# A graph layer on one core: messages dealt over more half tiles, the store of sums and the first u moved later

## The chip, the cores and the metric

One NeuronCore of a Trainium2 chip runs the whole program. The metric is the time of one execution in device microseconds (us), the median of the runs made.

## The reference, cut to what matters

Two graph layers over N = 1250 nodes with D = 1024 features, each followed by a layer norm of x + layer(x). All is float32. The first layer is a relational one with a gate, over E = 20000 edges of 8 types:

```
out = x @ root + bias
for r in range(8):
    mask = (edge_type == r)
    sums = segment_sum(x[src] * mask[:, None], dst)
    mean = sums / maximum(segment_sum(mask, dst), 1)[:, None]
    out = out + mean @ weight[r]
u = out
z = concatenate([u, x]) @ w_gate + b_gate
h = tanh(u) * z + x * (1 - z)
```

The second is a graph convolution: h = x @ W, messages h[src] * norm summed by destination, plus the self loops and a bias, then relu.

## The kernel before

**The tiling.** The nodes are NT = 10 tiles of 128 rows; D is KT = 8 blocks of 128, and every product is made by halves of 512 columns. x is turned once and split into a high and a low part, each weight likewise, and a product is three matmuls (high by high, high by low, low by high). Instead of averaging first, the kernel computes y = x @ weight[r] for every type and half, 16 units of 10 tiles, and after them 4 more units (root and the x part of the gate, two halves each). `gemm` (L789) makes one tile of a unit in two half tiles of 12 matmuls. Half tiles are counted by one number, the step: 20 for a unit, STEPS_GEMM = 400 for all, and from 400 to STEPS_ALL = 420 follow the 20 tiles of `gate_upper` (L885), the product of the upper half of u's columns with the gate's weights.

**The messages.** Each edge needs its row of y, scaled, summed into its destination. The edges are sorted by destination early on into NPAIR = 92 pairs of tiles of 128 edges. This is done twice, once for each half of the columns: the first run after the y of the first 8 units is stored, the second after the other 8. For each pair POOL gathers two tiles of rows from y by index (L700, slots of WORK and RAW), ACT scales the first (`scale_row`, L1124), DVE adds the second (`msg_sum`, L1557 and L1559), ACT makes the high part (`msg_high`, L1130), DVE the low part (`msg_low`, L1564), PE multiplies by the one-hot matrix (`message_pair`, L812 and L813), and DVE adds PE's bank into the sums U in WORK (`msg_add`, L1571), three pairs later than `msg_sum`. There are SLOTS = 4 slots of each kind.

**What sets the order.** Every engine's order is written out by hand. A table, made by `spread`, deals the 92 pairs evenly over a range of steps, RUN0_FROM to RUN0_TO (229 to 313) and RUN1_FROM to RUN1_TO (324 to 408), so over 84 half tiles each, 8 of which hold two pairs. PE does the pairs behind the half tile of their step, ACT and DVE do them LEAD = 2 steps ahead, among their own work for the tiles (`evac` L1095 and `w_high` L1088 on ACT, `w_low` L1324 on DVE).

**Between the runs.** POOL waits for all sums of the first run, stores them to agg in HBM (L707), waits until that has landed, and loads the bias into the first tile of U (`bias_into_sums`, L685). DVE waits for the store too, adds an offset to the indices (L1660), and copies the bias over the other nine tiles of U (`start_sums`, L1635). POOL's second gathers wait for the 16 units of y to be stored and for DVE's new indices.

**The tail.** After the second run DVE makes u for the first node tile (`make_u`, L1672 and L1673) from the stored half of the sums, the half in U and the root product that SP loads into ROOT (`load_root` L514, `load_u` L518); PE turns its upper half (`turn_u`, L933) before step TURN0_STEP = 412, and that of the second tile before TURN1_STEP = 416; ACT splits it (`u_high`, L1218) and takes the tanh (`tanh_u`, L1224); DVE makes the low part (`u_low`, L1683). Until step 420 ACT also takes the tiles of `gate_upper` (`take_upper` L1153, store L1158); each waits until the store two before it has landed. Then come, on PE, the lower gate products (`gate`, L951) of tiles 0 to 2 and the turning of the first normed x (`turn_x1`, L960); on DVE `make_u(2)`, the gate's bias for two tiles (L1705, L1706), L1720, eight low parts of the next weights (L1677), `make_z(0)` (L1713), `u_low(2)`, and `blend(0)` with its norm (to L1697). The release of USUM, which one u after the other passes through, is by u_turned and tanh_done.

## Time and profile before

| what | us |
|---|---|
| median of 3 runs | 1675.14 |
| lowest, highest | 1673.42, 1677.86 |
| the profiled execution's own time | 1668.23 |
| its span, first to last instruction | 1666.4 |
| PE busy, of the span | 1616.6 (97%) |
| DVE, POOL, ACT busy | 1120.9, 710.1, 681.3 |

The span leaves out 1.8 us of the execution's own time. Starts in the trace are us from the span's start. Matmuls are pipelined, so that a "busy" PE says little of its pace: how far one matmul starts behind the last, and what a stretch of known matmuls takes, says more. "<-issue" names a wait for nothing that the profile shows, "<-remote" one whose releaser it can't name.

### The profile page before, as it was taken

The numbers are of one execution on the slowest core, as the hardware profiler recorded it, in microseconds if no ns is written. First come the engines' busy times: TensorE is split into PE (matmuls) and PEld (weight loads), VectorE is DVE, ScalarE is ACT, GpSimd is POOL, SyncE is SP. The second block draws the span as 40 slices with busy tenths as digits, with TensorE's granted clock in tenths as the row PEclk, the third lists the DMA queues.
The fourth block names the chain that finished last, engine by engine and source line by source line (L and its number), as shares of the span: only waits on it lengthen the run. The fifth ranks groups of instructions, "written<-read, shape, count | busy, mean of one in ns | idle before, by whom it ended". The sixth has DMA issues, their size and how long they took to land.

```text
span 1666.4 us, 23836 instructions
## 1 busy us (share of the span) xinstructions
PE 1616.6 (97%) x7947; PEld 1307.5 (78%) x7947; DVE 1120.9 (67%) x1885; ACT 681.3 (41%) x1239; POOL 710.1 (43%) x649
## 2 busy tenths in 40 slices
PE   8999999999999999999999999999999998999997
PEld 7888888888877777787787778778787787788886
DVE  4856556565366666567777776578787858676586
ACT  3211121111278888645554553445455553222100
POOL 1001777777500000056766662677677604322000
PEclk9999999999999999999999999999999999999999
DMA  6323444344312112367776774777677885756743
GB/s 231 111 83 101 109 119 130 103 132 111 100 57 76 63 65 70 131 213 214 215 215 198 225 208 150 212 230 209 205 218 244 291 279 186 263 208 207 274 161 114
DMA packets 122124, 280.34 MB, mean 168 GB/s; under 512 B 23142, under 2 KB 24406, under 8 KB 121872
## 3 DMA queue, kind: packets, MB, share of 16 engines
q0 software_dynamic: 38256, 104.17, 22.2%
q1 hardware_dynamic: 46912, 98.19, 18.8%
q10 hardware_dynamic: 36832, 76.44, 12.2%
q8 instruction: 65, 1.06, 0.3%
q14 instruction: 59, 0.48, 0.1%
HBM read 209.97 MB, written 83.10 MB: 176 GB/s over the span
## 4 chain that ended last, share of the span: by engine, by line
PE 89%; DVE 3%; ACT 2%; issue 2%; DMA 2%; POOL 1%; ACTq 0%; DVEq 0%; SPq 0%; POOLq 0%
PE PG L789 64%; PE PG L978 6%; PE PG L1045 5%; PE PM L812 3%; PE PM L801 3%; PE PM L813 3%; PE PG L885 2%; PE PG L951 2%; DMA y<-STAGE 1%; PE PM L847 1%; ACT TALLY L1143 1%; PE PM L830 1%; ACT SRCFAR L1115 0%; PE PM L771 0%; PE PM L960 0%
## 5 line engine op out<-in xcount | busy, mean ns | idle before, releaser
L789 PE MATMUL PG<-WHI,XHI 128*128 128x512 f32 x1600 | 637.2, 398 | 7.8 <-issue 4.5
L789 PE MATMUL PG<-WHI,XLO 128*128 128x512 f32 x1600 | 627.3, 392 | 5.1 <-issue 4.9
L789 PE MATMUL PG<-WLO,XHI 128*128 128x512 f32 x1600 | 626.6, 392 | 2.7 <-issue 2.6
L789 PEld LDWEIGHTS PG<-WHI,XHI 128*128 128x128 f32 x1600 | 302.6, 189 | 76.7 <-issue 8.9
L789 PEld LDWEIGHTS PG<-WHI,XLO 128*128 128x128 f32 x1600 | 302.0, 189 | 71.5 <-issue 7.8
L789 PEld LDWEIGHTS PG<-WLO,XHI 128*128 128x128 f32 x1600 | 302.5, 189 | 63.6 <-issue 3.7
L1095 ACT ACTIVATE STAGE<-PG 128x512 f32<-128x512 f32 x200 | 118.8, 594 | 461.0 <-PE PG L789 393.6
L1324 DVE TENSOR_TENSOR WLO<-WRAW,WHI 128x512 fp32r<-128x512 f32 x176 | 121.6, 692 | 232.9 <-ACT WHI L1088 187.2
L700 POOL DMA_INDIRECT WORK<-y,REC x184 | 203.9, 1108 | 103.6 <-issue 56.1
L700 POOL DMA_INDIRECT RAW<-y,REC x184 | 205.7, 1118 | 84.9 <-issue 49.0
L661 POOL DMA_INDIRECT records<-RREC,IDX x160 | 210.3, 1314 | 61.0 <-issue 43.7
L1571 DVE TENSOR_TENSOR WORK<-WORK,PM 128x512 f32 x184 | 125.2, 680 | 58.9 <-remote 32.2
L1550 DVE TENSOR_TENSOR WORK<-WORK,TALLY 128x1280 int16 x92 | 75.8, 824 | 56.4 <-ACT TALLY L1143 53.7
L1088 ACT ACTIVATE WHI<-WRAW 128x512 fp32r<-128x512 f32 x176 | 109.5, 624 | 5.9 <-ACT STAGE L1095 3.6
L682 POOL DMA_DIRECT2D edge_count<-WORK x1 | 0.6, 647 | 245.6 <-DVE WORK L1550 245.6
L740 POOL TENSOR_TENSOR RSTD<-VAR,MINUS_HALF 128x1 f32<-128x1 f32 x20 | 11.0, 552 | 187.7 <-DVE VAR L1695 187.7
L1130 ACT ACTIVATE SPHI<-RAW 128x512 fp32r<-128x512 f32 x92 | 57.9, 630 | 69.7 <-DVE RAW L1557 48.0
L1124 ACT ACTIVATE WORK<-WORK,REC 128x512 f32<-128x512 f32 x92 | 65.9, 717 | 42.9 <-DMA WORK<-y,REC 32.7
L1130 ACT ACTIVATE SPHI<-WORK 128x512 fp32r<-128x512 f32 x92 | 57.8, 628 | 60.1 <-DVE WORK L1557 38.3
L812 PE MATMUL PM<-SPHI,ONEHOT 128*128 128x512 f32 x184 | 73.7, 400 | 7.7 <-issue 7.6
L1143 ACT ACTIVATE TALLY<-PM 128x640 int32<-128x640 f32 x92 | 64.9, 706 | 38.6 <-PE PM L801 35.9
L1124 ACT ACTIVATE RAW<-RAW,REC 128x512 f32<-128x512 f32 x92 | 66.0, 717 | 33.1 <-DMA RAW<-y,REC 20.2
(266 smaller groups left out, 2312.6 us busy)
## 6 DMA issues: line engine op xcount, KB each, us to landing
y<-STAGE ACTq DMA_DIRECT2D x220, 256.0 KB
WRAW<-in_L_gnn_weight_dram SPq DMA_DIRECT2D x128, 256.0 KB
EDGE_ROWS<-edge_rows POOLq DMA_DIRECT2D x10, 1000.0 KB
WRAW<-in_L_gnn_w_gate_dram SPq DMA_DIRECT2D x32, 256.0 KB
WORK<-y SPq DMA_DIRECT2D x15, 512.0 KB, 4.8
WORK<-x SPq DMA_DIRECT2D x10, 512.0 KB, 4.7
WORK<-in_x_dram SPq DMA_DIRECT2D x9, 512.0 KB, 3.7
XROWS<-in_x_dram SPq DMA_DIRECT2D x9, 512.0 KB
```

The lines of the kernel that those rows point to most:

```text
L661: pool.indirect_dma_start(out=rec_d, out_offset=bass.IndirectOffsetOnAxis(ap=IDX[0:EPART, b, j:j + 1], axis=0), in_=RREC[0:EPART, b, j, :] ...
L700: pool.indirect_dma_start(out=raw[tile % (2 * SLOTS)], out_offset=None, in_=y_d[0:(run + 1) * YROWS, :], in_offset=bass.IndirectOffsetOnAx ...
L789: last = pe.matmul(PG[:, bank, :], lhs[:, k, t * P:(t + 1) * P], rhs[:, j % 2, k, :], start=(k == 0 and n == 0), stop=(k == KT - 1 and n = ...
L812: pe.matmul(PM[:, slot, :], ONEHOT[:, slot, :], sp_hi[:, slot, :], start=True, stop=False)
L978: last = pe.matmul(PG[:, h_bank(t) + h, :], lhs[:, k * P:(k + 1) * P], rhs[:, k, h * HW:(h + 1) * HW], start=(m == 0 and n == 0), stop=(m ...
L1045: last = pe.matmul(PG[:, 2 * b + h, :], c_hi[:, s * P:(s + 1) * P], part[:, h * HW:(h + 1) * HW], start=(s == order[0] and n == 0), stop=( ...
L1088: nc.scalar.activation(high[:, k, :], raw[:, k, :], ACT.Copy).then_inc(w_hi, 1)
L1095: nc.scalar.activation(STAGE[:, b, :], PG[:, jt % 4, :], ACT.Copy).then_inc(evac_done, 1)
L1124: nc.scalar.activation(raw[2 * slot], raw[2 * slot], ACT.Copy, scale=REC[:, 2 * pair, 1:2].bitcast(F32)).then_inc(row_scaled, 1)
L1130: nc.scalar.activation(sp_hi[:, slot, :], raw[2 * slot + 1], ACT.Copy).then_inc(msg_hi, 1)
L1324: V.tensor_tensor(low[:, k, :], raw[:, k, :], high[:, k, :].bitcast(F32), ALU.subtract).then_inc(w_split, 1)
L1571: V.tensor_tensor(acc, acc, PM[:, n % SLOTS, :], ALU.add).then_inc(pair_added, 1)
```

## The change

The messages of the first run are dealt over steps 229 to 317 (88 half tiles, 4 of which hold two pairs) and those of the second over 324 to 413 (89, with 3). The first u is turned before step 417 instead of 412, and the second after step 420 instead of before 416; PE makes the second half of the first lower gate product before it turns the third u. DVE no longer waits for the store of sums before it changes the indices at step 321. POOL issues the first 8 gathers of the second run, then waits for the store of the sums, then loads the bias; DVE copies the bias over U behind `msg_sum` of the fourth pair. SP's loads for the first u stand at its 8th turn instead of its 6th.

```diff
--- before.py
+++ after.py
@@ -71,10 +71,10 @@
 SORT_TILES = PLACE_TILE + PLACE_TILES * CHUNKS
 SETUP_STEP = 148
 COUNT_FROM, COUNT_TO = 151, 217
-RUN0_FROM, RUN0_TO = 229, 313
-RUN1_FROM, RUN1_TO = 324, 408
-TURN0_STEP, TURN1_STEP = 412, 416
-SUMS0_STEP, SUMS1_STEP = 219, 321
+RUN0_FROM, RUN0_TO = 229, 317
+RUN1_FROM, RUN1_TO = 324, 413
+TURN0_STEP = 417
+SUMS0_STEP, ROWS1_STEP = 219, 321
 LEAD = 2
 STEPS_GEMM = SUBSTEPS * (UNITS_Y + 4) // 2
 STEPS_ALL = STEPS_GEMM + 2 * NT
@@ -560,12 +560,11 @@
                 sp.wait_ge(upper_done, 2 * (t - 2))
                 if t < KT:
                     load_gate_slice(1, t)
-                if t == 5:
+                if t == 7:
                     sp.wait_ge(msg_split, 2 * NPAIR - 2)
                     load_root(0)
                     sp.wait_ge(msg_split, 2 * NPAIR - 1)
                     sp.dma_start(USUM[:, 0:HW], agg_d[0:P, :]).then_inc(sums0_in, 16)
-                if t == 7:
                     load_u(1)
             load_u(2)
             sp.wait_ge(u0_summed, NT)
@@ -694,6 +693,9 @@
                 pool.wait_ge(rows_free, run + 1)
 
                 for tile in range(ETILES):
+                    if run == 1 and tile == 2 * SLOTS:
+                        pool.wait_ge(agg_out, 16)
+                        bias_into_sums(1)
                     pair = tile // 2 + run * NPAIR
                     after(pool, msg_split if tile % 2 else pair_summed, pair - (SLOTS - 1))
                     pool.sem_inc(passed_pool, 1)
@@ -705,8 +707,6 @@
                 if run == 0:
                     pool.wait_ge(pair_added, NPAIR)
                     pool.dma_start(agg_d[0:NPAD, :].rearrange("(g p) n -> p g n", p=P), U).then_inc(agg_out, 16)
-                    pool.wait_ge(agg_out, 16)
-                    bias_into_sums(1)
 
 
             def load_gcn(h, c):
@@ -981,12 +981,11 @@
                     last.then_inc(h_done, 1)
 
             turn_u(0)
-            steps(TURN0_STEP, TURN1_STEP)
+            steps(TURN0_STEP, STEPS_ALL)
             turn_u(1)
-            steps(TURN1_STEP, STEPS_ALL)
             gate(0, 0)
+            gate(0, 1)
             turn_u(2)
-            gate(0, 1)
             gate(1, 0)
             gate(1, 1)
             gate(2, 0)
@@ -1256,10 +1255,9 @@
 
             u_high(0)
             tanh_u(0)
-            steps(TURN0_STEP + 1, TURN1_STEP + 1)
+            steps(TURN0_STEP + 1, STEPS_ALL + 1)
             u_high(1)
             tanh_u(1)
-            steps(TURN1_STEP + 1, STEPS_ALL + 1)
             gcn_high(0, 0)
             gcn_high(0, 1)
             u_high(2)
@@ -1580,6 +1578,8 @@
 
             def message_step(pair, run):
                 msg_sum(pair, pair % SLOTS, run)
+                if run == 1 and pair == SLOTS - 1:
+                    start_sums(1)
                 if pair >= SLOTS - 1:
                     msg_add(pair - (SLOTS - 1), pair - (SLOTS - 1), run)
                 msg_low(pair, pair % SLOTS, run)
@@ -1655,12 +1655,10 @@
             V.tensor_scalar(LARGE[:, :], DEG_MAX[0:1, :], float(EXACT), None, ALU.is_gt).then_inc(large_ready, 1)
             steps(RUN0_FROM - LEAD, RUN0_TO, messages=ahead(RUN0_PAIRS), run=0)
             last_adds(0)
-            steps(RUN0_TO, SUMS1_STEP)
-            dve.wait_ge(agg_out, 16)
+            steps(RUN0_TO, ROWS1_STEP)
             V.tensor_scalar(REC[:, :, 0], REC[:, :, 0], float(YROWS), None, ALU.add).then_inc(rows_free, 1)
-            start_sums(1)
-            steps(SUMS1_STEP, RUN1_FROM - LEAD)
-            steps(RUN1_FROM - LEAD, TURN0_STEP - 3, messages=ahead(RUN1_PAIRS), run=1)
+            steps(ROWS1_STEP, RUN1_FROM - LEAD)
+            steps(RUN1_FROM - LEAD, RUN1_TO, messages=ahead(RUN1_PAIRS), run=1)
             last_adds(1)
 
             def make_u(t):
@@ -1744,12 +1742,11 @@
                 V.tensor_tensor(low[:, HW:D], PM[:, 3, :], high[:, HW:D].bitcast(F32), ALU.subtract).then_inc(x1_split, 1)
 
             make_u(0)
-            steps(TURN0_STEP - 3, TURN0_STEP + 1)
+            steps(RUN1_TO, TURN0_STEP + 1)
             u_low(0)
             make_u(1)
-            steps(TURN0_STEP + 1, TURN1_STEP + 1)
+            steps(TURN0_STEP + 1, STEPS_ALL + 2)
             u_low(1)
-            steps(TURN1_STEP + 1, STEPS_ALL + 2)
             make_u(2)
             gate_bias(0)
             gate_bias(1)
```

DVE's order where the second run starts, before. L1660 changes the indices, COPY is `start_sums`:

```order
L1324 TENSOR_TENSOR WLO<-WRAW,WHI 128x512 x3
L1660 TENSOR_SCALAR REC<-REC 128x184
L1635 COPY WORK<-WORK 128x4608
L1557 SCALAR_TENSOR_TENSOR WORK<-WORK,REC 128x512
L1559 TENSOR_SCALAR ONEHOT<-IOTA,REC 128x128
L1564 TENSOR_TENSOR SPLO<-WORK,SPHI 128x512
L1557 SCALAR_TENSOR_TENSOR WORK<-WORK,REC 128x512
```

And with the change, from the third pair's `msg_sum` (L1555) on; `msg_low` is L1562, `msg_add` ends in L1569:

```order
L1555 SCALAR_TENSOR_TENSOR RAW_69<-RAW_69,REC 128x512
L1557 TENSOR_SCALAR ONEHOT<-IOTA,REC 128x128
L1562 TENSOR_TENSOR SPLO<-RAW_69,SPHI 128x512
L1555 SCALAR_TENSOR_TENSOR RAW_70<-RAW_70,REC 128x512
L1557 TENSOR_SCALAR ONEHOT<-IOTA,REC 128x128
L1635 COPY WORK<-WORK 128x4608
L1542 TENSOR_LOAD GROUP
L1542 ISA x2
L1569 ISA
L1569 TENSOR_TENSOR WORK<-WORK,PM 128x512
L1562 TENSOR_TENSOR SPLO<-RAW_70,SPHI 128x512
```

The copy now stands behind four `msg_sum` and ahead of the first `msg_add` and of the fourth pair's low part.

ACT's order in the tail, before. STAGE<-PG is `take_upper`, SPHI<-PM `u_high`, the one behind it `tanh_u`, XHI<-GCNRAW the next weights' high parts:

```order
L1153 ACTIVATE STAGE<-PG 128x512
L1158 DMA y<-STAGE 128x512
L1218 ACTIVATE SPHI<-PM 128x512
L1224 ACTIVATE WORK<-USUM 128x1024
L1153 ACTIVATE STAGE<-PG 128x512
L1158 DMA y<-STAGE 128x512
L1088 ACTIVATE WHI<-WRAW 128x512
L1153 ACTIVATE STAGE<-PG 128x512
L1158 DMA y<-STAGE 128x512
L1153 ACTIVATE STAGE<-PG 128x512
L1158 DMA y<-STAGE 128x512
L1153 ACTIVATE STAGE<-PG 128x512
L1158 DMA y<-STAGE 128x512
L1212 ACTIVATE XHI<-GCNRAW 128x512 x8
```

And with the change:

```order
L1152 ACTIVATE STAGE<-PG 128x512
L1157 DMA y<-STAGE 128x512
L1217 ACTIVATE SPHI<-PM 128x512
L1223 ACTIVATE TANH<-USUM 128x1024
L1087 ACTIVATE WHI<-WRAW 128x512
L1152 ACTIVATE STAGE<-PG 128x512
L1157 DMA y<-STAGE 128x512
L1152 ACTIVATE STAGE<-PG 128x512
L1157 DMA y<-STAGE 128x512
L1152 ACTIVATE STAGE<-PG 128x512
L1157 DMA y<-STAGE 128x512
L1217 ACTIVATE SPHI<-PM 128x512
L1223 ACTIVATE WORK<-USUM 128x1024
L1211 ACTIVATE XHI<-GCNRAW 128x512 x8
```

`u_high` and `tanh_u` of the second u stand behind the last `take_upper` and its store, where before three more `take_upper` followed them.

DVE's order in the tail, before. SPLO<-PM is `u_low`, the two USUM rows are `make_u`, GATE<-GATE the gate's bias:

```order
L1683 TENSOR_TENSOR SPLO<-PM,SPHI 128x512
L1672 TENSOR_TENSOR USUM<-SUMS,WORK 128x512
L1673 TENSOR_TENSOR USUM<-WORK 128x512
L1324 TENSOR_TENSOR WLO<-WRAW,WHI 128x512
L1598 TENSOR_TENSOR XLO<-PG,XHI 128x4x128
L1324 TENSOR_TENSOR WLO<-WRAW,WHI 128x512
L1598 TENSOR_TENSOR XLO<-PG,XHI 128x4x128
L1683 TENSOR_TENSOR SPLO<-PM,SPHI 128x512
L1324 TENSOR_TENSOR WLO<-WRAW,WHI 128x512
L1672 TENSOR_TENSOR USUM<-SUMS,WORK 128x512
L1673 TENSOR_TENSOR USUM<-WORK 128x512
L1705 TENSOR_TENSOR GATE<-GATE,X_76 128x1024
```

And with the change:

```order
L1681 TENSOR_TENSOR SPLO<-PM,SPHI 128x512
L1670 TENSOR_TENSOR USUM<-SUMS,WORK 128x512
L1671 TENSOR_TENSOR USUM<-WORK 128x512
L1322 TENSOR_TENSOR WLO<-WRAW,WHI 128x512
L1681 TENSOR_TENSOR SPLO<-PM,SPHI 128x512
L1670 TENSOR_TENSOR USUM<-SUMS,WORK 128x512
L1671 TENSOR_TENSOR USUM<-WORK 128x512
L1703 TENSOR_TENSOR GATE<-GATE,X_76 128x1024
```

The rows of DVE are the same ones, but `u_low(1)` and `make_u(2)` now wait for ACT's last rows above.

## Rows read from the trace of the kernel before

**Rows 1.** The page: busy us by engine, share of the span, instructions.
```profile
PE 1616.6 (97%) x7947; PEld 1307.5 (78%) x7947; DVE 1120.9 (67%) x1885; ACT 681.3 (41%) x1239; POOL 710.1 (43%) x649
```

**Rows 2.** Windows: the first run, the second run. us, busy (count) by engine, PEclk, DMA share, GB/s.
```profile
731.00:1020.00 289.00, 277.40 (x1180) 224.08 (x1180) 220.72 (x398) 155.10 (x258) 193.93 (x176) 0.98 0.69 206
1053.00:1343.00 290.00, 278.71 (x1200) 225.24 (x1200) 226.56 (x408) 158.36 (x266) 199.00 (x177) 0.98 0.75 230
```

**Rows 3.** The chain in order of time: matmuls of tiles with nothing between.
```profile
405.15 54.51 PE PG L789 x240
```

**Rows 4.** Who PE waited for, 731 to 1343 us: total us, times, longest.
```profile
PE PG L789 <- issue: 12.0, 22, 1.7
PE PM L812 <- issue: 7.6, 8, 2.1
```

**Rows 5.** Timeline of all engines, 810 to 820 us. Columns: start, us, instruction, [idle before <-releaser].
```profile
810.49 0.39 PE L813 MATMUL PM<-SPLO,ONEHOT 128*128 128x512 f32 x1
...
815.49 0.58 PE L789 MATMUL PG<-WHI,XLO 128*128 128x512 f32 x1 [1.02 <-issue]
...
817.83 0.69 DVE L1571 TENSOR_TENSOR WORK<-WORK,PM 128x512 f32 x1 [3.88 <-remote]
...
818.46 0.63 PE L812 MATMUL PM<-SPHI,ONEHOT 128*128 128x512 f32 x1
...
818.89 0.63 PE L813 MATMUL PM<-SPLO,ONEHOT 128*128 128x512 f32 x1
```

**Rows 6.** POOL's timeline between the runs.
```profile
1022.60 1.04 POOL L707 DMA_DIRECT2D agg<-WORK  x1 [12.93 <-DVE WORK L1571]
1032.69 0.59 POOL L685 DMA_DIRECT2D WORK<-in_L_gnn_bias_dram  x1 [9.05 <-DMA agg<-WORK]
1043.01 1.06 POOL L700 DMA_INDIRECT WORK<-y,REC  x1 [9.73 <-DMA y<-STAGE]
...
1054.09 1.00 POOL L700 DMA_INDIRECT WORK<-y,REC  x1 [0.30 <-issue]
```

**Rows 7.** DVE's timeline at the second run's start.
```profile
1036.37 4.95 DVE L1635 COPY WORK<-WORK 128x4608 f32<-128x4608 f32 x1 [0.18 <-DMA WORK<-in_L_gnn_bias_dram]
...
1057.98 0.74 DVE L1557 SCALAR_TENSOR_TENSOR RAW<-RAW,REC 128x512 f32<-128x512 f32 x1
...
1061.11 0.69 DVE L1564 TENSOR_TENSOR SPLO<-RAW,SPHI 128x512 fp32r<-128x512 f32 x1 [1.59 <-issue]
```

**Rows 8.** PE's timeline of the same place.
```profile
1062.66 0.39 PE L812 MATMUL PM<-SPHI,ONEHOT 128*128 128x512 f32 x1
...
1068.40 0.39 PE L812 MATMUL PM<-SPHI,ONEHOT 128*128 128x512 f32 x1 [1.70 <-issue]
```

**Rows 9.** Timeline of the first run's start: POOL and DVE.
```profile
713.57 4.95 DVE L1635 COPY WORK<-WORK 128x4608 f32<-128x4608 f32 x1 [2.68 <-DMA WORK<-in_L_gnn_bias_dram]
...
715.92 1.00 POOL L700 DMA_INDIRECT WORK<-y,REC  x1 [0.30 <-issue]
```

**Rows 10.** PE's timeline of the tail.
```profile
1367.44 0.60 PE L933 MATMUL PM<-IDENT,USUM 128*128 128x128 f32 x4
...
1378.98 0.39 PE L885 MATMUL PG<-WHI,XLO 128*128 128x512 f32 x1
...
1397.00 1.09 PE L960 MATMUL PM<-IDENT,X 128*128 128x128 f32 x8 [0.77 <-DVE X L1697]
```

**Rows 11.** ACT's timeline of the tail.
```profile
1372.41 1.05 ACT L1224 ACTIVATE WORK<-USUM 128x1024 f32<-128x1024 f32 x1
...
1381.67 0.60 ACT L1153 ACTIVATE STAGE<-PG 128x512 f32<-128x512 f32 x1 [1.62 <-DMA y<-STAGE]
...
1382.67 4.28 ACT L1212 ACTIVATE XHI<-GCNRAW 128x512 fp32r<-128x512 f32 x8 [0.40 <-ACT STAGE L1153]
```

**Rows 12.** DVE's timeline of the tail.
```profile
1375.62 0.69 DVE L1672 TENSOR_TENSOR USUM<-SUMS,WORK 128x512 f32<-128x512 f32 x1
...
1395.17 1.78 DVE L1697 TENSOR_SCALAR X<-X,MV,RSTD 128x1024 f32<-128x1024 f32 x1 [0.69 <-POOL RSTD L740]
```

## The prediction

> **What bounds the kernel now.** The page comes first: PE is busy 97% of the span and DVE, the next, 67% [rows 1]. A share says little of a pipelined engine, so the second view is the chain in order of time, where 240 matmuls with nothing between take 54.51 us, 0.227 us each [rows 3]. A half tile of 12 is 2.73 us, a message pair of two 0.45. The third view is the windows. In the first run's stretch 1180 matmuls take 289 us and in the second's 1200 take 290 [rows 2]; at 0.227 they would take 268.0 and 272.5. So PE loses 21 and 17.5 us there, 38.5 in all, and that is what the change can win at most. The fourth is the list of PE's waits over the two runs: 7.6 us ahead of L812, where a message is awaited, and 12.0 us ahead of L789, where inside a half tile nothing is [rows 4]. The fifth is the timeline of one such place. At 815.49 PE sits idle for 1.02 us between matmuls of one half tile, DVE gets to the sum whose bank L813 was last seen filling at 810.49 only at 817.83, and the next matmuls start 0.43 us apart instead of 0.23 (818.46 and 818.89) [rows 5]: that is the lower of the two levels of PE's clock, 1.2 instead of 2.4 GHz, after an interval of waiting; the windows show a granted clock of 0.98 for both runs [rows 2]. The kernel is PE-bound with two kinds of loss in the runs: messages that come late, and stops that hit PE itself. All that stands ahead of step 229 is untouched.
>
> **The runs at a slower pace.** PE's work is the same, 92 pairs and 12 matmuls in every half tile, so nothing is added. A pair had (84 x 2.73 + 92 x 0.45) / 92 = 2.94 us; it gets 3.06 over 88 half tiles and 3.09 over 89. A gather takes POOL 1.00 us and 0.30 ahead of it when nothing holds it up [rows 9], 2.6 for a pair, so POOL keeps up with either pace. Half tiles with two pairs fall from 8 to 4 and 3. What this can take away for certain is part of the 7.6 us ahead of L812 [rows 4]. The bounds: nothing at the low end, since a lead of two half tiles stays a lead of two half tiles; at the high end all 38.5 us. I take 4.5 us, somewhat over half of the waits for messages, because that row is the only one that names messages. The 12.0 us inside half tiles and the clock they cost I leave, since the windows show the DMA engines 0.69 and 0.75 busy [rows 2] and the change moves the same bytes in 4 to 6% more time.
>
> **Between the runs.** Before, the store of sums was issued at 1022.60, the bias at 1032.69 when it had landed, and the first gather at 1043.01 after the last tiles of y [rows 6]. The last pair now stands four half tiles later, so the store goes out at about 1022.6 + 4 x 2.73 = 1033.5 and lands at about 1043.6. The eight gathers start at 1043.0 as before, since it is y that they wait for, and the ninth place in POOL's queue comes at 1054.09 [rows 6], ten us after the landing: POOL's new wait costs nothing, and were the store 10 us slower, the gathers behind it would be late by as much. The bias is issued at 1054.1 and lands 3.5 us later (1032.69 to the copy at 1036.37 less its 0.18 idle), at 1057.6 [rows 6, 7]. DVE reaches the copy behind the fourth `msg_sum`, at 1057.98 + 0.9 = 1058.9 [rows 7]. The copy takes 4.95 us [rows 7], then come the first `msg_add` and the fourth low part, 0.7 us each: done at 1065.3, where it was at 1061.8 [rows 7]. PE wants that pair at 1062.66 and so waits 2.7 us. But PE then stood until 1068.40 ahead of the fifth pair anyway [rows 8], and the new wait ends one half tile before that. The bounds are 0.3 (all but that swallowed) and 2.7 us; I take 1.5, the middle. DVE's idle slot at 1036 was free, so nothing is won by emptying it.
>
> **A rule that speaks against the moved copy.** In the first run the same copy ran from 713.57 for 4.95 us while a gather went out at 715.92 in its usual 1.00 us, 0.30 behind the one before [rows 9]. So by the rows a copy beside gathers costs POOL nothing, and the sum has no term for it. The Trainium skill, page "SBUF — State Buffer", section "SBUF: two separate sides", says that a float32 copy by VectorE within SBUF can hold a port that GpSimd needs to write its DMA descriptors, so that GpSimd's DMAs stand still for as long. By that rule the gathers of the fifth and sixth pair would be late by up to the copy's length. Here it stands against the row.
>
> **The tail.** Sums are complete later: the last pair's matmul is at step 412, about 1358.5, three adds later DVE makes the first u at about 1362, long before step 417 (1370). That is hidden under `gate_upper`. The second u is not. PE turns it after the last half tile, whose last matmul started at 1378.98 [rows 10]; without this turn ahead of it (0.60 us for four transposes, some 0.4 of it before the next matmul) the half tile ends at about 1378.8. ACT stands in order behind the last `take_upper`, which can start then if its stage is free, and which started at 1381.67 before, held by the store two before it [rows 11]. With its store it takes 1.0 us (1381.67 to 1382.67), `u_high`, of the same size, 0.6, and the tanh 1.05 [rows 11]. So `tanh_u(1)` ends between 1381.4 and 1384.3, and `make_u(2)`, which needs USUM free, starts there instead of at 1375.62 [rows 12]: 5.8 to 8.7 us later. What stands behind it on DVE is one line up to the end of the norm, whose last step starts at 1395.17, 19.5 us later [rows 12], and PE waited for that norm already, 0.77 us ahead of L960 at 1397.00 [rows 10]. PE's third lower gate product waits for `u_low(2)` in the same line, and PE's order offers it no other work. So nothing hides the delay, and it goes to the end in full. I take 7.3 us, near the middle.
>
> **The sum.** -4.5 + 1.5 + 7.3 = +4.3 us. The profiled execution took 1668.23 us, so it would take 1672.5. The median shown, 1675.14, is 6.9 us above that execution; on the median it is 1679.4.
>
> **The rivals.** Faster: the stops inside half tiles are themselves late messages in disguise (ACT and DVE hold the banks, POOL the slots), and 3 to 5% more air stops them from piling up. For it speaks that they occur only in the runs and that DVE was 3.88 us idle at 817.83 [rows 5]; against it, that no wait stands where PE stopped. Half of the 38.5 us gone, less 1.5 and 7.3, is -10.5: 1664.6 us. Slower: the loads of the tail. SP issues, in order behind `make_u(1)`, the third u's 0.75 MB, the bias's 0.5, the first gate's 1.0, 0.5 of x and the second gate's 1.0. At the second run's 230 GB/s [rows 2] these 3.75 MB take 16.3 us from about 1374.5, to 1390.8, and DVE wants the last of them 3.8 us behind the start of `make_u(2)` (two halves of `make_u` at 0.69 [rows 12], two additions of twice the width), at 1388.1 in the late case. From that point on every microsecond counts: 2.7 us more; with 8.7 and 2.7 at their upper bounds and nothing won the sum is +14.1, 1689.2 us. For it speaks that `take_upper` waited for a store already [rows 11]; against it, that the loads for two u before no longer stand ahead of the stores, which may then land sooner. Another is that the moved copy does hold POOL up for its 4.95 us: +9.3, 1684.4 us; the row of the first run [rows 9] speaks against it. By the rule named above that is what happens. Last, gain and loss cancel to the microsecond, 1675. That the change does not do what it says is excluded by the order of the instructions.
>
> **How the numbers follow.** A measurement of this kernel tells 0.3%, 5.0 us, from no change: 1670.1 to 1680.2 is "same". The forecast has 0.50; by its own terms it spans about 1669 (12 us won instead of 4.5, a tail of 5.8) to 1685 (nothing won), so of the 0.50 I put 0.02 on faster, 0.28 on the same and 0.20 on slower. The faster rival has 0.27, the loads 0.13, the copy 0.05, the draw 0.05. Faster: 0.02 + 0.27 = 0.29. Same: 0.28 + 0.05 = 0.33. Slower: 0.20 + 0.13 + 0.05 = 0.38. The range reaches from 1664, which leaves out about half of the faster case, to 1688, which leaves out half of the loads' case: 0.2 in all.
>
> **What would show it.** In the tail PE idles 6 to 9 us more, ahead of the third lower gate product (L951 before) and of the turning of the first x, and `make_u(2)` starts 2 to 5 us behind PE's last `gate_upper` matmul, where it was 3.4 ahead of it [rows 10, 12]. At the second run's start PE waits about 2.7 us for the fourth pair, with the copy on DVE just ahead. In the runs the waits ahead of the message matmuls fall from 7.6 to about 3 us, the count of stops inside half tiles stays at about five large ones, and the clock at 0.98. If the windows of the two runs lose under 20 us, the faster rival is right; if `make_u(2)` starts under 4 us later against PE's last half tile, my tail is wrong; if DVE waits for DMAs ahead of the gate's bias, the slower one is.

## The result, and where the time went

The change took 1665.18 us (median of 22 runs, 1660.24 to 1673.76), the kernel before 1673.03 (22 runs, 1659.26 to 1681.94). The ratio is 0.9959, with a 95% interval of 0.9945 to 0.9972: faster by 0.4%, or 7 us. The prediction said 4.3 us slower, 1679.4. Its range of 1664 to 1688 held the time, its direction was wrong, and that the time lies in the range is partly luck: the gain in the runs and the cost of the tail were both too small, by 15.9 and 7.0 us, and these errors partly cancel. In the profiled executions the span went from 1666.4 to 1661.6 us, so 4.8 us of the 7 can be found in the trace.

The page of the change, its first row:

```profile
PE 1612.4 (97%) x7947; PEld 1310.1 (79%) x7947; DVE 1120.2 (67%) x1885; ACT 682.9 (41%) x1239; POOL 713.1 (43%) x649
```

It reads like [rows 1]. The time has to be read between landmarks on PE's timeline: the first and last message matmul of each run, the last upper matmul of the gate, the turning of the first x. "Work" is what PE has in a stretch at 0.227 us for each matmul and 0.109 for each transpose, and "loss" is the rest of its length. "Tail" below is the stretch from the last upper matmul to the turning of the first x. In us:

| stretch | before | change |
|---|---|---|
| up to the first pair | 731.1 | 732.5 |
| first run: length, work, loss | 288.7, 267.5, 21.3 | 284.5, 278.4, 6.1 |
| between the runs | 33.2 (11 half tiles) | 23.1 (7) |
| second run: length, work, loss | 289.8, 269.7, 20.1 | 301.0, 284.6, 16.4 |
| last pair to last upper matmul | 36.2 | 20.8 |
| from there to the turning of the first x | 18.0 | 32.3 |
| from there to the end | 269.4 | 267.4 |

The two runs lose 22.5 us instead of 41.4. The tail gives 14.3 back. The windows over the two runs of the change, against [rows 2]:

```profile
732.00:1032.00 300.00, 296.44 (x1296) 243.54 (x1295) 224.74 (x405) 159.41 (x267) 200.33 (x178) 0.99 0.69 212
1040.00:1342.00 302.00, 292.86 (x1274) 238.98 (x1275) 237.41 (x420) 166.50 (x278) 201.53 (x181) 0.98 0.73 229
```

PE started 1296 matmuls in 300 us (0.231 each), where it was 1180 in 289 (0.245). Who PE waited for in the whole span, against [rows 4] (three rows of the list):

```profile
PE PG L951 <- DVE SPLO L1681: 11.8, 1, 11.8
PE PM L812 <- issue: 7.5, 5, 4.6
PE PG L789 <- issue: 5.2, 10, 1.0
```

The stops inside half tiles (L789) fell from 12.0 to 5.2 us. Part of the loss is PE's clock: behind the larger groups of stops it stood at the lower of its two levels for a while, as here before the change, where the granted clock is 0.50 and PE had been idle for 1.02 us ahead of 815.49 [rows 5]:

```profile
815.40:822.10 6.70, 5.83 (x13) 4.06 (x13) 4.20 (x8) 2.97 (x5) 2.70 (x3) 0.50 0.54 183
```

Before, such stretches fill 13.7 us of the first run and 10.2 of the second, in the change 3.4 and 10.2. Half of that is the most they can cost: 6.8 and 5.1 us before, 1.7 and 5.1 in the change.

The waits for messages (L812) kept their sum, but 4.6 of the 7.5 us are one wait, at the second run's start. And there is a wait that was not there, 11.8 us ahead of the third lower gate product, L951.

DVE's timeline of the tail shows what L951 waited for:

```profile
1365.01 0.69 DVE L1670 TENSOR_TENSOR USUM<-SUMS,WORK 128x512 f32<-128x512 f32 x1 [0.36 <-ACT WORK L1223]
...
1370.13 1.23 DVE L1703 TENSOR_TENSOR GATE<-GATE,X 128x1024 f32<-128x1024 f32 x1 [3.83 <-DMA X<-y]
...
1375.38 1.23 DVE L1703 TENSOR_TENSOR WORK<-WORK,ROWS_HI 128x1024 f32<-128x1024 f32 x1 [2.77 <-DMA ROWS_HI<-y]
...
1379.16 4.91 DVE L1675 TENSOR_TENSOR XLO<-GCNRAW,XHI 128x512 fp32r<-128x512 f32 x8
...
1385.18 0.68 DVE L1681 TENSOR_TENSOR SPLO<-PM,SPHI 128x512 fp32r<-128x512 f32 x1
```

`make_u(2)` starts at 1365.01, 3.1 us behind PE's last upper matmul (1361.90), where the prediction had 2 to 5. Then DVE waits 3.83 us for the first gate's rows and 2.77 for the second gate's, and everything behind them in its order is late: the low parts of the GCN weights, and `u_low(2)` at 1385.18, which PE wants.

SP issued the loads for these two waits at

```profile
1359.65 0.47 SPq L533 DMA_DIRECT2D X<-y  x1
...
1361.27 0.79 SPq L533 DMA_DIRECT2D ROWS_HI<-y  x1
```

which is 2.3 and 0.6 us ahead of the last upper matmul. Before, they went out 15.4 and 10.0 us ahead of it (1378.98), and DVE had no wait at the second gate's rows:

```profile
1363.63 0.77 SPq L533 DMA_DIRECT2D X<-y  x1
...
1368.94 0.47 SPq L533 DMA_DIRECT2D ROWS_HI<-y  x1
```

```profile
1379.34 1.23 DVE L1705 TENSOR_TENSOR WORK<-WORK,ROWS_HI 128x1024 f32<-128x1024 f32 x1
```

SP's order holds them behind `load_u(2)`, and that waits for `make_u(1)`, which in the change ends at 1357.65: the first u, turned five half tiles later, makes the loads late.

The second run's start, POOL's timeline and then DVE's:

```profile
1019.79 1.03 POOL L709 DMA_DIRECT2D agg<-WORK  x1 [13.11 <-DVE WORK L1569]
1031.00 1.05 POOL L702 DMA_INDIRECT WORK<-y,REC  x1 [10.18 <-DMA y<-STAGE]
...
1041.85 0.62 POOL L684 DMA_DIRECT2D WORK<-in_L_gnn_bias_dram  x1
...
1047.38 1.00 POOL L702 DMA_INDIRECT WORK<-y,REC  x1 [0.30 <-issue]
1048.68 1.00 POOL L702 DMA_INDIRECT RAW<-y,REC  x1 [0.30 <-issue]
1049.98 1.00 POOL L702 DMA_INDIRECT RAW<-y,REC  x1 [0.30 <-issue]
```

```profile
1046.98 4.95 DVE L1635 COPY WORK<-WORK 128x4608 f32<-128x4608 f32 x1
...
1053.78 0.69 DVE L1562 TENSOR_TENSOR SPLO<-RAW,SPHI 128x512 fp32r<-128x512 f32 x1
```

PE's fourth pair waited for that low part:

```profile
1054.57 0.77 PE L812 MATMUL PM<-SPHI,ONEHOT 128*128 128x512 f32 x1 [4.62 <-issue]
```

### The profile page after: what moved, and what is told of

It is laid out like the page before. It is cut to its first block, busy times and chain, and to the rows that moved or that the text cites. A ratio compares the mean times of both kernels' runs of the same rounds, so it can differ in the third digit from the quotient of the medians.

```text
span 1661.6 us, 23836 instructions
## 1 busy us (share of the span) xinstructions
PE 1612.4 (97%) x7947; PEld 1310.1 (79%) x7947; DVE 1120.2 (67%) x1885; ACT 682.9 (41%) x1239; POOL 713.1 (43%) x649
## 3 DMA queue, kind: packets, MB, share of 16 engines
q8 instruction: 65, 1.06, 0.3%
## 4 chain that ended last, share of the span: by engine, by line
PE 91%; DVE 3%; ACT 2%; issue 2%; DMA 1%; SPq 0%; ACTq 0%; POOL 0%; DVEq 0%; POOLq 0%
PE PG L789 64%; PE PG L978 6%; PE PG L1044 5%; PE PG L885 3%; PE PM L812 3%; PE PM L813 3%; PE PM L801 3%; PE PG L951 2%; DMA ROWS_HI<-y 1%; PE PM L847 1%; ACT TALLY L1142 1%; PE PM L830 1%; PE PM L960 0%; ACT SRCFAR L1114 0%; PE PM L771 0%
## 5 line engine op out<-in xcount | busy, mean ns | idle before, releaser
L789 PE MATMUL PG<-WHI,XHI 128*128 128x512 f32 x1600 | 635.7, 397 | 3.5 <-DVE WLO L1322 2.2
L789 PE MATMUL PG<-WHI,XLO 128*128 128x512 f32 x1600 | 626.3, 391 | 2.9 <-issue 2.8
L789 PE MATMUL PG<-WLO,XHI 128*128 128x512 f32 x1600 | 625.8, 391 | 1.2 <-issue 1.2
L789 PEld LDWEIGHTS PG<-WHI,XLO 128*128 128x128 f32 x1600 | 301.7, 189 | 68.0 <-issue 4.3
L789 PEld LDWEIGHTS PG<-WHI,XHI 128*128 128x128 f32 x1600 | 302.1, 189 | 67.2 <-issue 4.1
L789 PEld LDWEIGHTS PG<-WLO,XHI 128*128 128x128 f32 x1600 | 302.1, 189 | 63.1 <-issue 2.6
L702 POOL DMA_INDIRECT WORK<-y,REC x184 | 207.7, 1129 | 103.0 <-issue 55.0
L1569 DVE TENSOR_TENSOR WORK<-WORK,PM 128x512 f32 x184 | 125.2, 680 | 48.3 <-remote 35.0
L812 PE MATMUL PM<-SPHI,ONEHOT 128*128 128x512 f32 x184 | 72.6, 395 | 7.6 <-issue 7.5
```

Source lines behind the costliest of these rows:

```text
L702: pool.indirect_dma_start(out=raw[tile % (2 * SLOTS)], out_offset=None, in_=y_d[0:(run + 1) * YROWS, :], in_offset=bass.IndirectOffsetOnAx ...
L789: last = pe.matmul(PG[:, bank, :], lhs[:, k, t * P:(t + 1) * P], rhs[:, j % 2, k, :], start=(k == 0 and n == 0), stop=(k == KT - 1 and n = ...
L812: pe.matmul(PM[:, slot, :], ONEHOT[:, slot, :], sp_hi[:, slot, :], start=True, stop=False)
L1569: V.tensor_tensor(acc, acc, PM[:, n % SLOTS, :], ALU.add).then_inc(pair_added, 1)
```

## Experiments

The runs fell on different chips, and the kernel before takes 1673, 1655, 1673, 1670 and 1657 us on five of them. So a ratio is always against before on the same chip, and losses are compared with those of the same chip where there are any. Ratios have their 95% interval behind them; losses and tails are those of one profiled execution each.

### The change without its pace, and the pace without the rest

First chip, before at 1672.96 us in these four runs. The change with both runs at 84 half tiles again:

```diff
-RUN0_FROM, RUN0_TO = 229, 317
-RUN1_FROM, RUN1_TO = 324, 413
+RUN0_FROM, RUN0_TO = 229, 313
+RUN1_FROM, RUN1_TO = 324, 408
```

> The changed kernel with both runs dealt over 84 half tiles again, so only the moved store, copy and turns are left of the change. Theory 'pace' (the losses in the runs shrink because a pair has more time): the first run loses about 21 us again and the second about 20, the tail's 14 us and some 4 us at the second run's start remain, so 1673 + 18 = 1691 us or somewhat less. Rival 'chance' (the losses in the runs come and go whatever the pace, and the gain came from the moved store and copy): about the changed kernel's time, 1665 us, with 6 to 16 us lost in each run.

1693.57 us, 1.0104 (1.0063 to 1.0145); losses 23.2 and 18.0, tail 33.0, as theory "pace" had it. All that the change does besides its pace costs 20 us, and the pace wins 28.

The kernel before with its first run dealt over 229 to 317, with the moved store and copy that this needs, and with its second run and tail as they were:

> The kernel before with the first run alone over 88 half tiles, which needs the moved store and copy; the second run over 84 and the tail as before. Theory 'pace': the first run's loss falls from 21 to under 10 us, the second run's start costs up to 4 us more, and the median is 1673 - 11 + 4 = 1666 us or less. Rival 'chance': the first run loses 15 to 27 us as before and the median is 1673 to 1679 us.

1664.18 us, 0.9954 (0.9931 to 0.9978); losses 6.3 and 25.7, tail 18.5. The first run's gain alone is as large as that of the whole change, although the second run, with the moved copy and its old pace, loses 5.6 us more than before. And the other way, the first run over 80 half tiles, 229 to 309:

> The kernel before with the first run over 80 half tiles, a faster pace (2.82 us for a pair instead of 2.94). Theory 'pace': the first run loses much more than 21 us, over 30, and the median is 1681 us or more, since POOL's two gathers take 2.8 us on average. Rival 'chance': the first run's loss stays at 15 to 27 us and the median within 3 us of 1673.

1679.3 us, 1.0049 (1.0019 to 1.0078); losses 28.9 and 21.3, a little less than the 30 us and 1681 us of theory "pace". Loss against pace is 28.9, 23.2, 6.3 us for 80, 84 and 88 half tiles. But the more telling view is the windows of one stretch of 286 us, first run, for 80, 84 (the first kernel of this part) and 88 half tiles:

```profile
732.00:1018.00 286.00, 270.61 (x1133) 216.75 (x1133) 219.53 (x397) 152.72 (x254) 197.99 (x176) 0.97 0.67 204
```

```profile
732.00:1018.00 286.00, 273.35 (x1158) 220.13 (x1157) 216.27 (x393) 153.80 (x257) 198.53 (x176) 0.98 0.68 206
```

```profile
732.00:1018.00 286.00, 281.38 (x1233) 230.36 (x1232) 222.81 (x402) 156.59 (x263) 197.22 (x176) 1.00 0.69 211
```

POOL issued its 176 gathers in each, and PE did 1133, 1158 or 1233 matmuls beside them. Between first and last pair lie 285.5, 290.6 and 284.8 us. **The length of the first run hardly depends on the number of half tiles in it.** The 92 pairs take about 3.13 us each (285 / 91) whatever PE does in between, so half tiles put between them are free until PE's own work fills the stretch. The figure is that of this chip. On the second one below two runs over 84 half tiles took 276.0 and 278.0 us and two over 88 took 280.8 and 278.8, again nearly the same, and there 88 half tiles with their 278.4 us of work fill it. The second run holds to this only in part: on the first chip it takes 287.7 to 295.4 us over 84 half tiles and 296.5 and 301.0 over 89, for 14.9 us more work.

### The tail

The change with its turns of u at 415 and 417, the second one ahead of PE's last half tile again:

```diff
-TURN0_STEP = 417
+TURN0_STEP, TURN1_STEP = 415, 417
```

> The changed kernel with the first u turned before step 415 and the second before step 417, the gate's products and the turn of the third u in the old order. Theory 'tail': the 14 us that the tail lost hang on the second u alone, which stood behind the last tile of the upper gate product and held up the loads behind it; the 11.8 us that PE waited ahead of the third lower gate product fall under 1, from PE's last upper gate matmul to the turning of the first x it is about 18 us instead of 32.3, and the median is about 1665 - 13 = 1652 us. Rival 'loads' (the gate's rows are late because the messages end later and the DMA engines are full): DVE still waits several us for the gate's rows, and no more than 3 to 7 us come back, about 1660 us.

1662.17 us, 0.9931 (0.9906 to 0.9956). `make_u(2)` now starts 2.8 us ahead of the last upper matmul, as before the change, and yet the tail is 29.1 us, as rival "loads" had it:

```profile
1355.59 0.69 DVE L1672 TENSOR_TENSOR USUM<-SUMS,WORK 128x512 f32<-128x512 f32 x1 [1.88 <-DMA WORK<-y]
...
1362.08 1.23 DVE L1705 TENSOR_TENSOR GATE<-GATE,X 128x1024 f32<-128x1024 f32 x1 [5.20 <-DMA X<-y]
...
1369.30 1.23 DVE L1705 TENSOR_TENSOR WORK<-WORK,ROWS_HI 128x1024 f32<-128x1024 f32 x1 [4.73 <-DMA ROWS_HI<-y]
```

What was won at `make_u(2)` is spent waiting for the same two loads. They went out 6.5 and 4.5 us ahead of the last upper matmul (1358.38), earlier than in the change but still later than before. From DVE's start on the second gate's rows to the turning of the first x it is 17.7 us before, 18.9 in the change and 18.2 here: the tail follows the landing of these rows. The next kernel takes the second of them out of the line, in DVE's order alone:

```diff
             gate_bias(0)
-            gate_bias(1)
             less_rows(0)
-            for k in range(KT):
+            for k in range(KT - 1):
                 gcn_low(k)
+            gate_bias(1)
+            gcn_low(KT - 1)
```

> The change with its turns at 415 and 417 (1662.2 us), and on VectorE the sums of the second gate (which waited 4.73 us for the loads of ROWS_HI and stand ahead of the subtraction of the rows, eight low parts of the GCN weights and the third u's low part) moved behind the seventh of those low parts. The loads are issued as before. Theory L (the tail is long because VectorE stands in order behind the gate's loads): the time between PE's last upper matmul and the turning of the first x falls from 29.1 to about 24 us, and the run by 4 to 5 us to 1657 to 1658. Rival M (the second u and its tanh make the tail late, as the prediction had it; loads are hidden): nothing to win, 28 to 30 us and 1661 to 1663. Rival N (the wait for the loads only moves to the low parts, whose weights come by the same DMA engines): 27 to 29 us, 1660 to 1662.

Second chip, 1647.38 us, 0.9949 (0.9927 to 0.997), tail 22.8, against 28.0 us for the next kernel below, which has the old order, on the same chip. DVE's line no longer has a gap behind the first gate's rows:

```profile
1350.72 1.22 DVE L1705 TENSOR_TENSOR GATE<-GATE,X 128x1024 f32<-128x1024 f32 x1 [4.40 <-DMA X<-y]
...
1354.49 4.30 DVE L1677 TENSOR_TENSOR XLO<-GCNRAW,XHI 128x512 fp32r<-128x512 f32 x7
1358.72 1.22 DVE L1705 TENSOR_TENSOR WORK<-WORK,ROWS_HI 128x1024 f32<-128x1024 f32 x1
```

The same kernel on a third chip, beside the change:

> The change with its turns at 415 and 417 and the sums of the second gate behind seven low parts of the GCN weights on VectorE, as run before on another chip (0.9949 there), now beside the change itself. The edit to the tail is worth 22.8 against 28.0 us between last upper matmul and turning of the first x there. Theory L: that difference does not depend on the chip: the tail is 22 to 24 us, against 30 to 33 us in the change beside it, and the time is 8 to 10 us under that of the change. Rival: on a chip where transfers land later VectorE waits for the second gate's loads at its new place as well, and the tail is 26 us or more. (The label names another edit; what is run is this one.)

1658.26 us, 0.9909 (0.9888 to 0.9931), tail 22.8; the change beside it 1666.15 us, tail 34.1. So the tail got 11.3 us shorter on a chip where transfers had been suspected to land later, and the time 7.9 us (8 to 10 were expected). A version between both tails, second run over 324 to 411, turns at 414 and 416, the same order on DVE:

> The change with the second run over 324 to 411 (87 half tiles), turns at 414 and 416, and the second gate's sums behind seven low parts. Theory L (the tail grows with the lateness of the last pair, through the loads): last upper matmul to turning of the first x 19 to 21 us (before 18.0, the change 32 to 34, with the new order 22.8), the second run's loss as at 88, ratio 0.988 to 0.990. Rival T (the pace of the second run must be 88 or slower to help): its loss is 16 us or more, ratio 0.992 to 0.995.

Fourth chip, 1660.71 us, 0.9947 (0.9923 to 0.997); tail 24.1, the second run's loss 16.9. The figures are Rival T's. Of the tail's 24.1 us, where 19 to 21 were expected, 3.4 are a stop of PE ahead of L951 that no wait explains. Its ratio is worse than the 0.9909 of the version with the longer second run, but that was another chip, so it is not shown that the two half tiles are the reason.

### The second run's start

The bias copied from the last tile of U in nine copies of one tile, one ahead of each of nine adds (with the turns at 415 and 417):

```diff
+            def start_sum(g):
+                if g == 0:
+                    dve.wait_ge(bias_in, 32)
+                V.tensor_copy(U[:, g, :], U[:, NT - 1, :]).then_inc(work_clear, 1)
+                dve.wait_ge(work_clear, g + 2)
```

> The change with its turns at 415 and 417 (ratio 0.9931 measured, 1662.2 us), and the second run's copy of the bias (4.95 us of VectorE in one piece behind the fourth sum) cut into nine one-tile copies of some 0.6 us, one ahead of each of nine adds. Theory K (the copy is what makes the fourth pair late at the second run's start): PE's 4.6 us ahead of the message matmuls goes, the loss of the second run falls from 11.9 to about 8 us, and the time by 3 to 4 us to 1658 to 1659. Rival: the gathers of the fifth pair and on are late anyway, as before at 1068.40, and the wait only moves to the next pair: loss 11 to 12 us, 1661 to 1663.

Second chip, 1652.1 us, 0.9985 (0.9969 to 1.0). PE's waits from 1030 to 1075 us:

```profile
PE PM L812 <- issue: 4.0, 6, 1.1
```

The one wait of 4.6 us became six of up to 1.1. The loss of the second run was 6.7 us, and 7.0 in the kernel of the shorter tail, which has the copy in one piece on the same chip: nothing won, the wait only moved, as the rival had it. Then the pairs themselves later (on top of the shorter tail):

```diff
-RUN1_FROM, RUN1_TO = 324, 413
+RUN1_FROM, RUN1_TO = 326, 413
```

> The kernel of the shortened tail (turns at 415 and 417, second gate's sums later; ratios 0.9949 and 0.9909 on two chips), with the second run's pairs dealt over 326 to 413, 87 half tiles, instead of 324 to 413. Theory S (the 4.4 to 4.8 us PE waits for the fourth pair there come from the late start of the gathers, since nine small copies only spread the wait over six pairs): two half tiles more give the gathers 5.4 us, the wait falls under 1 us, and the time by 3 to 4 us: ratio 0.988 to 0.990. Rival (the pace of 87 gives back what the start wins): loss of the run stays at 7 to 15 us, ratio 0.991 to 0.995.

Fourth chip, 1655.73 us, 0.9904 (0.9878 to 0.993); the same waits:

```profile
PE PM L812 <- issue: 1.0, 1, 1.0
```

Beside it on this chip the version between both tails, which starts at 324, had two such waits of 6.1 us in all, one of 4.5. So most of the wait is gone, and the gathers' late start against the pairs is what makes the first pairs late; the copy adds to it. In the profiles with the second run of before an early pair is late as well, by 1.6 to 4.9 us. The run's loss was 12.5 us, within the rival's 7 to 15, and the ratio lies between the two forecasts. The time is no more than 0.0005 better than the same kernel's from 324 on another chip, which cannot be told from nothing.

### What holds the messages up

The kernel before, with gathers that skip the rows of seven of the run's eight units, so that an eighth of the bytes move:

```diff
-                        bounds_check=(run + 1) * YROWS - 1, ...
+                        bounds_check=run * YROWS + NPAD - 1, ...
```

> The kernel before, with its pace of 84, but every gather moves only the rows whose index lies in the first of the run's eight units (the others are outside its bounds and are skipped), so about an eighth of the bytes move while POOL issues the same 360 gathers and every wait stays. The messages of the other seven edge types are left out of the computation. Theory A (a pair is late because its rows land late while the DMA engines are busy; the slower pace gives the transfer air): the losses of the two runs, 21.3 and 20.1 us before, fall under 8 us each, the time to about 1645. Theory B (a pair is late because of the order of work on ACT, DVE and POOL, whose instructions are the same here): the losses stay at 16 to 21 us, the time within 5 us of before. My prediction's split (only what waits for messages can go, the stops inside half tiles are PE's own): the stops stay and the losses fall by 5 us at most.

Second chip, 1655.32 us, 1.0009 (0.9987 to 1.0031); losses 8.4 and 15.4. The time is Theory B's; the losses fit neither theory whole and cannot be judged, since there is no profile of before on this chip. Beside it ran LEAD = 3:

> The kernel before with LEAD = 3 instead of 2: every pair's sum, high and low part are made one half tile (2.73 us) earlier against the matmuls; the pace stays 84. Theory A (single pairs land late by less than a half tile, air of any kind helps): a lead helps like a pace, losses down from 21 and 20 us to under 12 each, ratio 0.990. Theory C (late pairs pile up, because at 84 the messages come hardly faster than they are used, so what counts is the pace at which they may fall behind and catch up): the lead changes little, losses 17 to 22 us, ratio 0.998 to 1.003, since the slots of the ring still come free only behind the matmuls. My prediction (a lead of two half tiles stays a lead of two half tiles, 4.5 us to win): between, 1668 to 1673.

1654.87 us, 1.0003 (0.9983 to 1.0022), losses 10.5 and 15.1. By the time an earlier start of each pair is worth nothing, as Theory C had it; its losses of 17 to 22 us did not come, but on this chip the run above loses as little. To read the first of the two, before, the change and the same kernel ran together on a third chip:

> The kernel before, unchanged, for its losses on the chip of these four runs. On one chip it took 1673 us with losses of 21.3 and 20.1 us in its two runs; on another it took 1655 us, and no profile of it is there. If the difference between the chips lies in the runs of messages, then the losses here go with the time: 21 and 20 us at about 1673, about 10 and 14 us at about 1655, and all else (up to 731 us, tail 18 us, 269 us behind it) is the same. If it lies elsewhere, the losses are 21 and 20 us at either time.

1673.81 us, losses 17.4 and 19.1. Its tail took 26.9 us, with one unexplained stop of 6.8 us ahead of L951; in the other profiles with the tail of before it is 18.0 to 21.1, so a single tail can be off by several us.

> The change, unchanged, on the same chip as the run above. Theory P (at a pace of 88 and 89 the first run loses about 6 us and the second, with its start, about 16, whatever the chip; the tail costs 14): where before loses 41 us the change wins 5 to 8 us, and where before loses only 24 us it wins little or nothing: ratio 0.996 at 1673 and 0.997 to 1.003 at 1655. Theory Q (the gain is in proportion to what before loses): the ratio would be the same to 0.1%, 0.996, on both.

1666.15 us, 0.9951 (0.9933 to 0.997); losses 10.0 and 11.2, tail 34.1. Here it says no more than the first measurement did: the chip was one where before loses much.

> The kernel before at its pace of 84 with gathers that skip all rows but those of the run's first unit (messages of the other seven edge types are left out), a second time, now beside a profile of before on the same chip. Theory A (bytes in flight make pairs late): losses in both runs less than half of those of before beside it. Theory B (order of work and pace, not bytes): losses within 4 us of those of before in each run, ratio 0.997 to 1.003.

1671.77 us, 0.9983 (0.9959 to 1.0006); losses 22.4 and 23.8. The windows of the first run, before and then the eighth:

```profile
733.00:1018.00 285.00, 273.46 (x1180) 221.75 (x1180) 220.66 (x398) 154.73 (x258) 198.12 (x176) 0.99 0.68 209
```

```profile
732.00:1022.00 290.00, 277.64 (x1179) 223.28 (x1179) 221.38 (x399) 154.56 (x258) 196.53 (x176) 0.98 0.29 88
```

The DMA engines are 0.29 busy instead of 0.68, and the losses do not shrink (the profiled execution was the slowest of its eight). By the ratio the bytes are worth 0.4% at most, 7 us, so they are not the main cause.

Next, the first run over 88 half tiles, with the moved store and copy as above, but with eight half tiles that have two pairs and four that have none:

```diff
+for k in range(4):
+    a = RUN0_FROM + 22 * k + 10
+    left = [p for s in range(a, a + 4) for p in RUN0_PAIRS[s]]
+    RUN0_PAIRS.update({a: left[0:1], a + 1: left[1:3], a + 2: left[3:], a + 3: []})
```

> The kernel before with its first run over 88 half tiles, as once already (loss 6.3 us, ratio 0.9954), but with eight half tiles that have two pairs, as at a pace of 84, and four that have none, two to seven half tiles off each added double. The second run is that of before. Theory D (a half tile with two pairs is what makes messages late; the change helps because there are four instead of eight): first run's loss 15 to 21 us, ratio 0.999 to 1.003. Theory P (the mean pace counts: what is late is made up for in the air, wherever it lies): 6 to 10 us, ratio 0.995 to 0.998.

Fourth chip, 1669.82 us, 0.9984 (0.9962 to 1.0006), first run's loss 12.2; the two kernels with four doubles on this chip lost 8.5 and 9.5. Neither theory's figure, in the loss or in the ratio; the second run lost 27 us here, so the ratio says little of the first. The doubles cost some 3 us. How much 84 half tiles lose on this chip was not profiled; against the 17 to 23 us of other chips that take about 1673 us the mean pace is the larger part.

Then plain loads of 128 rows each, in place of the gathers by index (the choice of rows is left out of the computation):

```diff
-                    pool.indirect_dma_start(
-                        out=raw[tile % (2 * SLOTS)], ...
+                    pool.dma_start(raw[tile % (2 * SLOTS)],
+                                   y_d[run * YROWS + tile % 64 * P:run * YROWS + (tile % 64 + 1) * P, :])...
```

> The kernel before at its pace of 84, with every gather by index replaced by a plain load of 128 consecutive rows of y of the same size on the same queue, so that messages of the wrong rows are summed (the choice of rows by index is left out of the computation). All waits stay. Theory G (the stops of 3 to 5 us on VectorE, POOL and PE come from the gathers by index): the losses of the two runs fall under 8 us each, the time by 20 us or more. Theory B (they come with the order of work on ACT, DVE and POOL at this pace, whatever brings the rows): 15 to 24 us each, the time within 8 us of before.

1630.02 us (two runs), 0.9753 (0.9717 to 0.979), at the pace of 84 with its eight doubles:

```profile
732.00:1000.00 268.00, 267.93 (x1183) 221.62 (x1182) 220.54 (x400) 154.88 (x258) 95.67 (x175) 1.00 0.77 249
```

The loss is zero in both runs (-0.4 and -0.2), though more bytes move per us than with the gathers (249 GB/s against 206 to 212). The clock was never lowered (1.00). POOL's column fell to half: 547 ns for a load, where a gather has 1103. POOL's rows from 745 to 1010 us, of before and of this kernel:

```profile
L700 POOL DMA_INDIRECT RAW<-y,REC x84 | 92.6, 1103 | 38.5 <-issue 21.6 <-DVE RAW L1557 10.8 <-DVE SPLO L1564 6.0
```

```profile
L700 POOL DMA_DIRECT2D RAW<-y x84 | 45.9, 547 | 75.5 <-DVE SPLO L1562 46.2 <-DVE RAW L1555 25.8 <-issue 0.5
```

With gathers more than half of POOL's idle time is "issue", the 0.30 us ahead of each; with plain loads it is waiting for slots to come free, and PE paces the messages. But POOL alone does not pace them before: beside its 46.2 us of "issue" it waited 36.0 us for slots in this window, in a few waits of up to 5.3 us:

```profile
POOL RAW L700 <- DVE RAW L1557: 10.8, 4, 5.3
POOL WORK L700 <- DVE RAW L1557: 7.4, 4, 3.8
POOL WORK L700 <- DVE WORK L1557: 5.2, 2, 4.7
```

Its gathers and the gaps ahead of them make 2.82 us of the 3.17 that a pair takes in this run. The rest is waiting for slots, while PE loses its 21.3 us: both stand still at times, and neither can make up for it. The run with plain loads changes two things at once, POOL's time and whatever else a gather by index does. To see whether POOL's time alone does it, two small operations went ahead of each plain load:

```diff
+                    link(nc.gpsimd.tensor_tensor(RSTD[:, :], DINV[:, 0:1], MINUS_HALF[:, 0:1], ALU.pow))
+                    link(nc.gpsimd.tensor_tensor(RSTD[:, :], DINV[:, 0:1], MINUS_HALF[:, 0:1], ALU.mult))
```

> The plain loads in place of gathers by index, as run once (losses gone, 1630 us, POOL some 0.55 us per tile), and ahead of each of them two tiny operations on POOL whose result is not used, so that POOL needs about 1.3 to 1.5 us per tile, as with the gathers (mean 1.11 to 1.13 and 0.30 ahead, 2.82 to 2.87 us per pair against the 2.94 that PE takes at 84). The wrong rows are summed, as in that run. Theory Z (POOL's pace per pair, nearly PE's own, is the cause: what comes late cannot be made up for): losses of 12 us or more in each run, the time within 12 us of before. Theory G (something that the gathers by index do besides, which stops other engines' hand-overs for 3 to 5 us, is needed for the losses): losses under 5 us each, the time under 1640 us on a chip where before takes 1670.

Fifth chip, 1810.45 us, 1.0925 (1.0884 to 1.0966). The delay came out too long: 1.95 us per tile (355.6 us over 182 tiles) instead of 1.43. So the run does not tell what was asked of it, whether POOL's old pace with plain loads brings the losses of before back. It tells two other things. The first run took 355.6 us, 3.91 per pair, and POOL waited only 1.0 us for a slot between 745 and 1010 us, so here POOL does set the pace and PE follows it, whatever the pace of 84 says. And of what PE waited for between 730 and 1030 us there are two rows in all:

```profile
PE PM L814 <- issue: 44.2, 36, 4.3
PE PG L791 <- DVE WLO L1326: 0.4, 2, 0.2
```

All of it stands ahead of message matmuls (L814), nothing inside half tiles. Nor does DVE wait for `<-remote` here or with the quick plain loads. DVE's wait for `<-remote` is in all eighteen profiles with gathers by index, 6.1 to 44.8 us from 700 us on, and in neither of the two without. PE's stops inside half tiles go with it but not one for one: the kernel of the shorter tail has none on the second chip.

Last, the best so far with two more half tiles in its first run:

```diff
-RUN0_FROM, RUN0_TO = 229, 317
+RUN0_FROM, RUN0_TO = 227, 317
```

> The best of the kernels so far (second run over 326 to 413, shortened tail; 0.9904) with the first run's pairs dealt over 227 to 317, 90 half tiles instead of 88: a pair then has (90 x 2.725 + 92 x 0.454) / 92 = 3.12 us, POOL needs 2.85. Theory Z (air above POOL's pace): the first run's loss falls from 8.5 to 5 us or less, ratio 0.987 to 0.990. Rival (the first gathers now start too near to the first pairs, or the stops that are left are not a matter of air): loss 8 us or more, ratio 0.990 to 0.993.

1646.6 us, 0.9928 (0.9901 to 0.9954). The first run again takes 285.2 us, now with 283.9 of work in it and 1.4 lost:

```profile
727.00:1013.00 286.00, 284.36 (x1252) 235.05 (x1253) 223.25 (x403) 157.87 (x264) 193.60 (x176) 1.00 0.70 212
```

The loss is Theory Z's, the ratio is not; before took 1657 us on this chip, so there may have been less to win. On the first and fifth chip the first run's work thus went from 256.6 us (80 half tiles) to 283.9 (90) with its length at 284.5 to 290.6. This kernel and the two with the shorter tail (0.9904, 0.9909) beat the kernel before. Against the change only the one with 0.9909 ran side by side (0.9951), and beats it. Which of them is best was not settled.

## Why the prediction was wrong

**What bounds the kernel.** "The kernel is PE-bound with two kinds of loss in the runs" is the sentence that failed first. In the two runs the message chain sets the length, wholly or in part, and PE, 97% busy by the page, fills what it can. The share told nothing here: PE counts as busy for 277.4 us of the first run's window, where its matmuls at full pace take 268.0.

**The runs at a slower pace, -4.5 us.** This term was too small by a factor of more than four, and it decides the sign. The first run's loss fell by 15.2 us and the second's by 3.7, 18.9 in all, with the second run's start inside; with the start's own term (+1.5) the prediction had a net gain of 3.0 us. The wrong step is "so POOL keeps up with either pace", which rests on 1.00 us for a gather and 0.30 ahead of it, 2.6 for a pair. It took the shortest gather from [rows 9] for all of them. The mean is 1.10 to 1.14 us, 72 of 176 being over 1.1 in the first run of before, and 0.305 ahead: 2.81 to 2.89 us a pair. Against PE's 2.94 that leaves 0.1 us of air, not 0.34, and a stop of 3 to 5 us takes dozens of pairs to make up for. At 3.06 the air is twice as large, and, more to the point, the half tiles that fill it were going to be idle time. The mean alone would not have given the result: 92 pairs of 2.82 us are 260 us, less than PE's 267.5, and the run took 288.7. What is missing in both is the stops. How much of the loss is the stops and how much POOL's small air was not separated by any run, since the one made for it came out too slow. The Trainium skill, page "Perfetto Trace Analysis", section "What "DMA-bound" means", names this case: an issuing engine's queue that is solid with DMA slices is busy making descriptors, and can be the bound while the transfers are not. The trace agrees in part: between most gathers there are only 0.30 us, and an eighth of the bytes did not lower the losses; but POOL's queue was not solid, with 36.0 us of waits for slots in 265.

The prediction also left the 12.0 us inside half tiles out, as PE's own. They fell to 5.2 with the pace, and with plain loads there is none in either run. The clock's share, left out with them, fell by 5.1 us in the first run. The faster rival said this in words ("late messages in disguise") and had 1664.6 us, within 0.6 us of the median, and by the prediction's own count the windows of the two runs now lose 18.6 us, under the 20 it had named as this rival's sign. The half of 38.5 us that it took is close to the 18.9 measured; that the time fits as well is partly luck, since its tail was 7 us short too and the median it started from, 1675.14, is 2.1 us above that of the 22 runs. Its reason was not quite this one: banks and slots are where the lateness shows, and the stops come with POOL's gathers.

**Between the runs, +1.5 us.** The loss at the start was 7.7 us from 1049.6 to 1060.3 in the change and 3.7 in this profile of before, 4 more; PE's wait was 4.62 us where the upper bound had 2.7. Around these pairs the six profiles with gathers and the early copy of before lose 3.0 to 5.7 us, 4.4 in the mean, and the nine with the moved copy in one piece and pairs from 324 on lose 6.0 to 7.8, 7.1 in the mean. So the cost is some 2.7 us, the upper bound. The order was as told (gathers, ninth place, bias, copy behind the fourth sum), only 12 us earlier, because PE reached that place earlier: the first gather went out at 1031.00, not at 1043, and the store of the sums at 1019.79, not at 1033.5, since four more half tiles did not make the first run longer. The nine copies and the start at 326 show that the gathers' start is what counts.

**A rule that speaks against the moved copy.** The term was zero, and it is: beside the copy of 4.95 us at 1046.98 the gathers went out every 1.30 us, 1.00 each. By the Trainium skill, page "SBUF — State Buffer", section "SBUF: two separate sides", such a copy can hold GpSimd's descriptors up. In this trace it doesn't.

**The tail, +7.3 us.** It cost 14.3. The delay of `make_u(2)` is there: it came 3.1 us behind the last upper matmul instead of 3.4 ahead, 6.5 us later against PE (bounds 5.8 to 8.7). The wrong step is "That is hidden under `gate_upper`", said of the first u. Turned later, it moved `make_u(1)`, behind which SP holds all loads of the gates, so DVE found 3.83 + 2.77 = 6.6 us of waiting for the gates' rows behind `make_u(2)`. 6.5 and 6.6 make 13.1 of the 14.3; in the rest PE's clock can have a part, which was at its lower level from 1378.2 to 1391.8, from within its wait of 11.8 us ahead of L951. The loads alone set this line, though: with the turns back at 415 and 417 `make_u(2)` is early again and the wait for the same rows is longer, 5.20 and 4.73, so that the tail is only 3.2 us shorter. That is the slower rival's mechanism. Its issue time was right: 4.3 us ahead of the last upper matmul, and in the change the first of these loads went out at 1357.73, 4.2 ahead. It had the last rows land 12.0 us behind that matmul, measured 13.5. What failed is its price, 2.7 us, which it charged only on top of the latest `make_u(2)`. By its own figures DVE would start on the second gate's rows 11.4 us later than before wherever `make_u(2)` falls between its bounds, so that the tail term was 11.4, not 7.3. Forecast, faster rival and slower rival were all partly right, at once; they had been treated as cases of which one holds.

**The sum.** Measured by stretches: -18.9 in the runs (predicted -4.5 + 1.5), +14.3 in the tail (predicted 7.3), and some scatter elsewhere, for -4.8 between the two profiles. Had the run term been worked out from "the run keeps its length", it would have been about 9 half tiles x 2.73 = 24.5 us. The first run gave its 10.9 in full, and 4.2 more by its shorter length; the second had 14.9 us more work and grew 11.2 longer, which leaves 3.7.

## What to carry to other kernels

When two engines run beside each other, divide each one's time for a stretch by the units it handles there, with mean durations and the gap ahead of each, and compare: an engine at 97% of the pace of the one called the bound (here 2.85 us of 2.94) cannot catch up when anything stops it, and then neither can the other. A test that costs one run is to put less or more work beside the chain: if the stretch keeps its length, the work is free, and the way to win is to put more of it there. And before an instruction's delay is called hidden, look at what another engine issues behind it: here a shift of the first u made the gates' loads late, and they, not the second u, set the tail.

## What was not expected of the hardware

With gathers by index on POOL's queue there are stops that nothing in the records explains: DVE waits up to 4.9 us ahead of the add L1571, `<-remote`, for a matmul whose record ended earlier [rows 5], and PE stands inside half tiles. Two of DVE's waits between 732 and 1020 us of before:

```profile
DVE WORK L1571 <- remote: 16.8, 4, 4.9
DVE WORK L1571 <- PE PM L813: 13.7, 7, 3.8
```

They come at other places in each profile, at every pace, with an eighth of the bytes as well. With plain loads the wait for `<-remote` does not occur, at either speed of POOL. What in a gather brings them stays open.

A gather's own time depends on what DVE does beside it. In the first run of before the 74 gathers that overlap one of DVE's short `ONEHOT` instructions (L1559, 0.3 us) take 1.22 us in the mean and the 101 others 1.02. In all eighteen profiles with gathers it is 1.20 to 1.26 against 1.01 to 1.06; plain loads take the same time either way (0.547 us in the first run), and beside the long copy a gather takes 1.00. POOL's and DVE's rows:

```profile
749.55 1.18 POOL L700 DMA_INDIRECT RAW<-y,REC  x1 [0.30 <-issue]
751.03 1.00 POOL L700 DMA_INDIRECT RAW<-y,REC  x1 [0.30 <-issue]
```

```profile
750.43 0.32 DVE L1559 TENSOR_SCALAR ONEHOT<-IOTA,REC 128x128 fp32r<-128x128 f16 x1
```

So most of POOL's time above the 1.00 that the prediction took goes with DVE's work for the messages. No run changed that instruction, so that it is the cause, and what it costs the kernel, is not shown.

Also open is why one chip takes 1655 us and another 1673 for the same kernel; in the profiles that are there, much of the difference lies in the losses of the two runs (10.5 and 15.1 us with the longer lead on the one, 17.4 and 19.1 for before on the other).
